# Reordering TensorE's work ahead of a top-1 expert gather, and summing 0/1 masks in bf16

**Profiler page.** How to read it: one execution, slowest core, us unless ns; L and a number is a source line. 1 busy time by engine, 2 the same in 40 slices (tenths; PEclk the granted TensorE clock), 3 DMA queues, 4 the chain that set the end, 5 groups by cost and what they waited for, 6 DMA issues and landing times.

```text
span 501.5 us, 7786 instructions
## 1 busy us (share of the span) xinstructions
PE 455.6 (91%) x3075; PEld 281.7 (56%) x3080; DVE 280.1 (56%) x588; ACT 220.8 (44%) x442; POOL 111.9 (22%) x98
## 2 busy tenths in 40 slices
PE   6999999889999899987999999989889989899986
PEld 3534434485776445676754775765345544666552
DVE  3656785446555664787225663653567752465561
ACT  3155566332212164444233324532378755467460
POOL 1300000310101012554000006000255551394300
PEclk9999999979999999999899999999999999899999
DMA  8800000360000000000000002000011110111000
GB/s 297 338 2 1 2 1 0 109 215 0 2 1 0 1 0 2 0 2 2 1 0 0 1 2 84 1 1 0 1 21 23 23 21 15 30 23 22 1 21 22
DMA packets 5493, 16.17 MB, mean 32 GB/s; under 512 B 1489, under 2 KB 2386, under 8 KB 4946
## 3 DMA queue, kind: packets, MB, share of 16 engines
q1 hardware_dynamic: 5458, 15.68, 10.0%
HBM read 13.06 MB, written 0.52 MB: 27 GB/s over the span
## 4 chain that ended last, share of the span: by engine, by line
PE 67%; DVE 18%; issue 6%; ACT 4%; POOL 3%; DMA 1%; SPq 0%; DVEq 0%; ACTq 0%; POOLq 0%
PE PS L537 58%; PE PS L798 2%; PE PS L1160 2%; DVE mxd L2173 2%; DVE mx L1747 2%; DVE wmoe L1740 2%; POOL rstd L2376 2%; PE PS L565 2%; ACT wmoe L1581 1%; DVE keys L1865 1%; DMA cols<-cols_dram 1%; PE PS L626 1%; ACT PT L1414 1%; DVE PS L2166 1%; POOL wmoe L2406 1%
## 5 line engine op out<-in xcount | busy, mean ns | idle before, releaser
L2376 POOL TENSOR_TENSOR rstd<-veps,mhalf 128x4 f32<-128x4 f32 x16 | 16.4, 1034 | 241.5 <-DVE veps L1685 241.5
L537 PE MATMUL PS<-PTB,keys 128*64 128x128 f32 (+3 forms) x384 | 41.2, 377 | 0.0
L1581 ACT ACTIVATE wmoe<-PS,mxd 128x512 f32<-128x512 f32 (+3 forms) x64 | 33.2, 535 | 4.7 <-DVE mxd L2173 4.5
L1593 ACT COPY PTB<-PS 128x768 f32<-128x768 f32 (+1 forms) x24 | 20.9, 873 | 23.8 <-PE PS L1160 23.6
L1865 DVE TENSOR_REDUCE keys<-PS 128x9 f32<-128x693 f32 x32 | 26.5, 871 | 8.6 <-PE PS L537 8.6
L537 PE MATMUL PS<-cst 128*128 128x512 f32 (+2 forms) x66 | 30.0, 566 | 0.4 <-DVE x L1705 0.4
L537 PE MATMUL PS<-va,PT 128*128 128x72 f32 (+2 forms) x224 | 28.4, 277 | 0.9 <-ACT PT L1414 0.9
L537 PEld LDWEIGHTS PS<-PTB,keys 128*64 128x64 f32 (+2 forms) x384 | 20.7, 145 | 14.5 <-issue 11.6
L1359 ACT ACTIVATE sq<-PS 128x512 f32<-128x512 f32 x16 | 9.6, 599 | 43.0 <-PE PS L537 43.0
L537 PEld LDWEIGHTS PS<-va,PT 128*128 128x128 f32 (+1 forms) x224 | 26.4, 191 | 3.0 <-ACT PT L1414 2.0
L537 PE MATMUL PS<-keys,PTB 32*128 32x231 f32 (+2 forms) x448 | 27.1, 327 | 0.3 <-DVE wmoe L1761 0.3
(11 more groups left out here) (349 smaller groups left out, 954.5 us busy)
## 6 DMA issues: line engine op xcount, KB each, us to landing
wmoe<-w_dram SPq DMA_DIRECT2D x2, 2048.0 KB, 12.1
den<-wmoe SPq DMA_DIRECT2D x28, 64.0 KB, 2.3
wa<-wa_dram SPq DMA_DIRECT2D x4, 256.0 KB, 13.2
wlate<-ew_dram SPq DMA_DIRECT2D x2, 512.0 KB, 5.7
wd<-wd_dram SPq DMA_DIRECT2D x1, 1024.0 KB, 9.1
wlate<-wm_dram SPq DMA_DIRECT2D x1, 1024.0 KB, 4.7
cst<-const_dram SPq DMA_DIRECT2D x1, 754.5 KB, 8.0
cst<-const_dram SPq DMA_DIRECT2D x1, 551.0 KB, 5.5
```

Of the source, the lines that this page charges most:

```text
L537: return nc.tensor.matmul(o, l, r, start=start, stop=stop, skip_group_check=True)
L1581: A_(PR[n % 2][:, z, to:to + (t + 1) * 128], PS[:, ring_banks("turn", n).start + z, to:to + (t + 1) * 128], ACT.Exp, bias=mxd[:, n % 2, k, ...
L1593: nc.scalar.copy(PTR[n % 2][:, :, 0:width], PS[:, 4:6, 0:width]).then_inc(S("d_turned"), 1)
L2376: g.tensor_tensor(rstd[:, b, :], veps[:, b, :], mhalf[:], ALU.pow).then_inc(S("ln_rstd"), 1)
```

**Old kernel.**

| what | value |
| --- | --- |
| time, median of 3 | 501.42 us (500.17 to 501.61) |
| the profiled execution's own time | 503.28 us |
| its span in the profile | 501.5 us |
| mean granted TensorE clock | 0.986 |
| TensorE busy | 455.6 us, 91% of the span |
| VectorE busy | 280.1 us, 56% |
| ScalarE busy | 220.8 us, 44% |
| GpSimd busy | 111.9 us, 22% |
| chain of waits that ended last | TensorE 67%, VectorE 18%, issue 6%, ScalarE 4% |

**Computes.**

```python
logits = x_flat @ router_w                       # 1024 x 8
probs = softmax(logits); expert_idx = argmax(probs)
gate = take_along_axis(probs, expert_idx)
onehot = one_hot(expert_idx, 8)
pos = take_along_axis(cumsum(onehot, axis=0) - 1.0, expert_idx)   # rank inside the expert
keep = pos < C
expert_in[expert_idx, pos] += x_flat * keep      # gather by expert and rank
hidden = gelu(einsum('ecd,edf->ecf', expert_in, w1))
expert_out = einsum('ecf,efd->ecd', hidden, w2)
y = expert_out[expert_idx, pos] * (gate * keep)
```

**Modification.**

1. The keys of the third context and the first half of its values move up, ahead of the wait for the expert masks. The keys go to bank 1 instead of 6. ScalarE's part of it moves up likewise.
2. The products that sum 0/1 masks read the upper bf16 half of each f32 (`exact`), here and in the last layer's "ranks".
3. The turnings of slots and gates stand inside the gather, after tiles 1 and 4, slots first. Before, the gates' stood ahead of the gather and the slots' after tile 1. VectorE's sums for the gates and its placing of values are spread between the later masks.
4. The last tile of the gather does all of bank 0, then all of bank 1, and each half is signalled by itself. The experts 0 to 3 wait only for bank 0's half.

```diff
-KBANK = [4, 7, 6]
+KBANK = [4, 7, 1]
...
+            def exact(a):
+                return a.bitcast(BF16)[:, 1::2]
...
                 context_values(1, wa2, 0, 4)
+                context_keys(2, wa3, "bv3")
+                context_values(2, wa3, 0)
                 pe.wait_ge(S("moe_choice"), 2)
-                mm(PS[:, 0, 0:64], C("tri"), rt[:, 3, :], stop=False)
+                mm(PS[:, 0, 0:64], exact(C("tri")), exact(rt[:, 3, :]), stop=False)
                 for t in range(1, NT):
-                    last = mm(PS[:, 0, 8 * t:64], C("ones"), rt[:, 3, 0:64 - 8 * t], start=False, stop=(t == NT - 1))
+                    last = mm(PS[:, 0, 8 * t:64], exact(C("ones")), exact(rt[:, 3, 0:64 - 8 * t]), start=False, stop=(t == NT - 1))
                 last.then_inc(S("moe_cum"), 1)
                 pe.wait_ge(S("moe_htok"), 2)
                 context_values(1, wa2, 1)
-                context_keys(2, wa3, "bv3")
-                for b in range(B):
-                    context_values(2, wa3, b)
+                context_values(2, wa3, 1)
...
                 pe.wait_ge(S("at_k_placed"), 2)
-                pe.wait_ge(S("moe_choice"), 3)
-                turned(6)
-
-                for t in range(NT):
+                for t in range(NT - 1):
                     pe.wait_ge(S("moe_G"), t + 1)
                     pe.wait_ge(S("moe_parts"), (1, 4)[t // TB])
-                    for n, part in enumerate(hparts):
+                    for n in range(3):
                         for k in range(2):
-                            last = mm(...)
+                            last = gathered(t, n, k)
                     last.then_inc(S("moe_gathered"), 1)
                     if t == 1:
+                        turned(5)
+                    elif t == 4:
+                        pe.wait_ge(S("moe_choice"), 3)
                         pe.wait_ge(S("moe_bcopied"), 2)
-                        turned(5)
+                        turned(6)
+                pe.wait_ge(S("moe_G"), NT)
+                for k in range(2):
+                    for n in range(3):
+                        last = gathered(NT - 1, n, k)
+                    last.then_inc(S("moe_gathered"), 1)
 
                 arrived(pe, "w1", "w2")
                 pe.wait_ge(S("at_v_placed"), 4)
-                pe.wait_ge(S("moe_ein"), 2)
                 pe.wait_ge(S("moe_bcopied"), 4)
+                pe.wait_ge(S("moe_ein"), 1)
...
+                    if e == E // 2:
+                        pe.wait_ge(S("moe_ein_high"), 1)
...
# ScalarE
                 A_(rt[:, 2, :], rt[:, 1, :], ACT.Exp).then_inc(S("moe_exp"), 1)
+                context(2, "bk3", ACT.Tanh, "bo3")
                 act.wait_ge(S("moe_parts"), 2)
                 nc.scalar.copy(hparts[1][:, T:N], left_h[1]).then_inc(S("moe_parts"), 1)
-                context(2, "bk3", ACT.Tanh, "bo3")
-                for n, to in enumerate((gateb, destb)):
+                for n, to in enumerate((destb, gateb)):
...
-                act.wait_ge(S("moe_gathered"), NT)
-                nc.scalar.copy(ein[:, 512:1024], PS[:, 1, :]).then_inc(S("moe_ein"), 1)
+                act.wait_ge(S("moe_gathered"), NT + 1)
+                nc.scalar.copy(ein[:, 512:1024], PS[:, 1, :]).then_inc(S("moe_ein_high"), 1)
...
# VectorE
-                dve.wait_ge(S("moe_exp"), 1)
-                link(v.tensor_reduce(r8t[:, 7, :], v3(rt[:, 2, :]), AX.X, ALU.add))
-                v.reciprocal(r8t[:, 6, :], r8t[:, 7, :]).then_inc(S("moe_choice"), 1)
                 less_high(1).then_inc(S("moe_parts"), 1)
                 dve.wait_ge(S("moe_cum"), 1)
...
                     if t == 1:
-                        for b in range(B):
-                            for z in range(2):
-                                place_values(1, b, z)
+                        place_values(1, 0, 0)
+                        place_values(1, 0, 1)
+                    elif t == 2:
                         dve.wait_ge(S("moe_parts"), 3)
                         less_middle(1)
-                    elif 3 <= t < 7:
-                        place_values(2, *divmod(t - 3, 2))
-                dve.wait_ge(S("moe_gathered"), NT)
-                v.tensor_copy(ein[:, 0:512], PS[:, 0, :]).then_inc(S("moe_ein"), 1)
-                dve.wait_ge(S("moe_bcopied"), 4)
-                for e in range(E):
+                        dve.wait_ge(S("moe_exp"), 1)
+                        link(v.tensor_reduce(r8t[:, 7, :], v3(rt[:, 2, :]), AX.X, ALU.add))
+                        v.reciprocal(r8t[:, 6, :], r8t[:, 7, :]).then_inc(S("moe_choice"), 1)
+                    elif t == 4:
+                        place_values(1, 1, 1)
+                        place_values(2, 0, 0)
+                    elif 3 <= t < NT - 1:
+                        place_values(*{3: (1, 1, 0), 5: (2, 0, 1), 6: (2, 1, 0)}[t])
+                place_values(2, 1, 1)
...
+                dve.wait_ge(S("moe_gathered"), NT)
+                v.tensor_copy(ein[:, 0:512], PS[:, 0, :]).then_inc(S("moe_ein"), 1)
+                dve.wait_ge(S("moe_bcopied"), 2)
+                for e in range(E):
+                    if e == 1:
+                        dve.wait_ge(S("moe_gathered"), NT + 1)
+                    sent(e)
```

More of the change, by code:

```diff
@@ L933, in turned, with gathered @@
                     last.then_inc(S("moe_slots"), 1)
+                def gathered(t, n, k):
+                    return mm(PS[:, k, :], hparts[n][:, t * 128:(t + 1) * 128], GB[:, t % 2, k * 512:(k + 1) * 512],
+                              start=(t == 0 and n == 0), stop=(t == NT - 1 and n == 2))
                 pe.wait_ge(S("at_k_placed"), 2)
-                pe.wait_ge(S("moe_choice"), 3)
-                turned(6)
-                for t in range(NT):
+                for t in range(NT - 1):
                     pe.wait_ge(S("moe_G"), t + 1)
                     pe.wait_ge(S("moe_parts"), (1, 4)[t // TB])
-                    for n, part in enumerate(hparts):
+                    for n in range(3):
                         for k in range(2):
-                            last = mm(PS[:, k, :], part[:, t * 128:(t + 1) * 128], GB[:, t % 2, k * 512:(k + 1) * 512],
-                                      start=(t == 0 and n == 0), stop=(t == NT - 1 and n == 2))
+                            last = gathered(t, n, k)
                     last.then_inc(S("moe_gathered"), 1)
                     if t == 1:
+                        turned(5)
+                    elif t == 4:
+                        pe.wait_ge(S("moe_choice"), 3)
                         pe.wait_ge(S("moe_bcopied"), 2)
-                        turned(5)
+                        turned(6)
[4 more added lines that the diff above has]
+                    last.then_inc(S("moe_gathered"), 1)
                 arrived(pe, "w1", "w2")
                 pe.wait_ge(S("at_v_placed"), 4)
-                pe.wait_ge(S("moe_ein"), 2)
                 pe.wait_ge(S("moe_bcopied"), 4)
+                pe.wait_ge(S("moe_ein"), 1)
                 def up(e):
@@ L1201, in sparse @@
                     elif s == "ranks":
-                        mm(PS[:, 7, 0:64], C("tri"), selT[:, 0, :], stop=False)
-                        mm(PS[:, 7, 0:64], ident, selT[:, 1, :], start=False, stop=False)
+                        mm(PS[:, 7, 0:64], exact(C("tri")), exact(selT[:, 0, :]), stop=False)
+                        mm(PS[:, 7, 0:64], exact(ident), exact(selT[:, 1, :]), start=False, stop=False)
                         for t in range(1, TB):
-                            last = mm(PS[:, 7, 16 * t:64], C("ones"), selT[:, 0, 0:64 - 16 * t], start=False, stop=(t == TB - 1))
+                            last = mm(PS[:, 7, 16 * t:64], exact(C("ones")), exact(selT[:, 0, 0:64 - 16 * t]), start=False, stop=(t == TB - 1))
                     elif s == "gather":
@@ L1714, in place_values @@
                 n, first = len(full), VFIRST[a] * 128
-                dve.wait_ge(s_("values"), before(2, "values") + b + 1)
+                dve.wait_ge(s_("values"), before(2, "values") * (b + 1))
                 v.tensor_tensor(VA[a][:, b, z, 0:n, 0:64],
@@ L2015, in moe, with sent @@
                     if t == 1:
-                        for b in range(B):
-                            for z in range(2):
-                                place_values(1, b, z)
+                        place_values(1, 0, 0)
+                        place_values(1, 0, 1)
+                    elif t == 2:
                         dve.wait_ge(S("moe_parts"), 3)
                         less_middle(1)
-                    elif 3 <= t < 7:
-                        place_values(2, *divmod(t - 3, 2))
-                dve.wait_ge(S("moe_gathered"), NT)
-                v.tensor_copy(ein[:, 0:512], PS[:, 0, :]).then_inc(S("moe_ein"), 1)
-                dve.wait_ge(S("moe_bcopied"), 4)
-                for e in range(E):
+                        dve.wait_ge(S("moe_exp"), 1)
[7 more added lines that the diff above has]
+                place_values(2, 1, 1)
```

(2 more changed lines are left out.)

**Estimate beforehand.** TensorE was taken to bound the kernel. From 501.4 us, 6.5 us on the path to the first expert and 0.6 us in the last layer gave 494.3; a few tenths of slips made it 494.8 us, range 493.2 to 498.4.

**Outcome.** Run time went down by 1.4%.

The kernel after takes 494.49 us (median of 6, 492.06 to 496.68), and the kernel before beside it 501.48 us (median of 6, 500.17 to 503.05). The ratio is 0.9855 with a 95% interval of 0.9828 to 0.9883: 7.0 us, or 1.4%, faster. The profiled execution of the kernel after took 496.68 us with a span of 494.9 us, so its span is 6.6 us shorter than before's 501.5.

What follows compares the result with a forecast made beforehand.

Steps and rivals of the forecast that it cites:

- The bf16 sums: First layer's rank sums ahead of the gather: under 1 us instead of 3.58 us, one pass replacing two slow ones.
- The early context: TensorE's idle 1.74 us before the rank sums: third context's keys and first half, about 1.3 us at full clock, fill it.
- The gather: Between ranks and experts: can start near 108.0 us instead of 114.9; first expert near 120.5 instead of 127.1.
- Doing the last tile bank by bank: End of the gather: cutting the last tile by banks hides VectorE's copy of 0.69 us behind three matmuls.
- Moving the turning of the gates into the gather: Gather holds both turnings: 10.2 + 2.1 us, ending at 120.3; added VectorE work fits under 1.27 us a tile or slips tenths.
- The last layer's sums: Last layer's ranks: 10 instructions, spaced 0.11 us, fall to 5 short ones, about 0.6 us on a full TensorE.
- the clock's: Rank sums onward: TensorE stays busier, so the clock should hold, after about 0.50 from 105 to 112 us before.
- the 0.5 us set aside for slips: Whole kernel: a few tenths of slips raise the summed 494.3 us to the forecast 494.8 us.
- The rival that I had named: Low clock comes all the same, perhaps later: 3.5 us lost, time near 498 us; no chance of its own given.

**Why the prediction was right, and what its terms measured.**

I had said that the kernel is bound by TensorE from the rank sums to the first expert, that four edits there shorten that path by 6.5 us, that 0.6 us more falls in the last layer, and that the time becomes 494.8 us. It became 494.49 us. The main cause of the 7.0 us is that the path from the second residual to the first expert got shorter, in two parts: 3.4 us at the same clock (30.14 us with the old code at full clock, 26.76 us with the new), and about 2.4 us because fewer executions lose the clock there. The 2.4 us are what two unused matmuls alone gave, put into the stretch of 1.74 us in which TensorE stood idle ahead of the rank sums (the idle stretch): 498.96 us against 501.33. The last layer gives 0.86 us. Together 6.7 of the 7.0.

The 3.4 us, all from one execution each, in which the clock was full from the second residual to the first expert (the stage):

| the stage of the kernel | us |
| --- | --- |
| code before in this stage (another profile than the one of before, with the last layer's sums changed) | 30.14 |
| the same with two unused matmuls in the idle stretch | 30.15 |
| bf16 sums | 28.57 |
| bf16 sums and early third context | 27.57 |
| whole change | 26.76 |
| whole change, sums in f32 | 27.67 |
| whole change, third context late | 27.77 |

- The bf16 sums were to need under 1 us. Eight of them are followed after 0.22 us. Alone they take 1.57 us off the stage. With the context early they take off only 0.91: 1.59 us of sums (1.81 less 0.22), less about 0.68 us that TensorE then waits for the first mask, which VectorE makes from the sums in five short steps and one long one. The Trainium skill, "TensorE: Matmul & The Clock Gate", section "Weight-path perf modes — Fast Weight Load (FWL) and DoubleRow", says that weights that are not f32 load by a faster way where there are 128 of them. The trace agrees: a load took 98 ns in bf16 and 186 to 192 ns in f32, both at full clock.
- The early context was to fill the idle stretch with about 1.3 us of work. The work took 1.7 us (103.54 to 105.25 us) and left 0.20 us idle, and the stage became 1.0 us shorter, because the wait of 0.68 us for the first mask took the rest back.
- The gather was to start near 108.0 us and the first expert near 120.5. They started near 108.5 and at 121.00, and with the 0.57 us taken off by which the whole stage began later in that execution, 107.9 and 120.4: both as forecast.
- Doing the last tile bank by bank was to hide a copy of 0.69 us. TensorE's wait ahead of the experts fell from 0.98 to 0.23 us, so 0.75.
- Moving the turning of the gates into the gather, with VectorE's sums for the gates moved behind the first masks, gave 0.06 us: the gather started 0.60 us earlier, because VectorE started its first mask 0.63 us earlier, and took 0.54 us longer, with one more turning of 0.87 us in it. No run moved the two apart.
- The last layer's sums were to save 0.6 us and saved 0.86: I took 0.11 us for each of the five that go, and the five bf16 ones that stay are through in 0.28 us instead of five times 0.11.

The step that held least well is the clock's. I took the low clock of the one profile of before as part of the code, to be removed whole by keeping TensorE busy; it cost 33.41 - 30.14 = 3.3 us there. Filling the idle stretch does protect the clock, but whether the clock falls differs from execution to execution, and the code changes how often. A second profile of the unchanged stage, with the same idle stretch, kept full clock. A low stretch of 7 us lowers the mean clock of an execution by 0.007 (7 x 0.5 / 500), so the mean clocks give a rough count for the many executions without a profile:

| idle stretch | sums | executions with a mean clock of 0.989 or less |
| --- | --- | --- |
| there | f32 (code before in this stage) | 25 of 27 |
| there | bf16 | 6 of 13 |
| filled | f32 or bf16 | 2 of 24 |

The count is rough because the mean clock does not say where the clock was low, and other stages lose theirs too. The eight profiles show it: of the seven with full clock in the stage, six were at half clock for 3 to 7 us between 419 and 427 us, and one of these, with a mean clock of 0.993, ran 7 us of its last layer at half clock:

```profile
419.50:426.50 7.00, 6.24 (x73) 4.96 (x74) 2.00 (x3) 1.17 (x2) 0.07 (x1) 0.51 0.00 0
```

So an execution at 0.990 to 0.993 may have lost its clock in the stage or elsewhere. The cleanest pair is the two unused matmuls against the kernel before beside them: 2 of 10 against 15 of 15.

The median of the mean clock is 0.988 before and 0.993 after. That is 6.0 and 3.5 us lost, so about 2.5 us of the gain, in agreement with the 2.4 us that two unused matmuls gave in the idle stretch when nothing else was changed. So that the sum of 494.8 us came within 0.3 us was in part luck, by errors of opposite sign: 3.3 us of clock were booked where 2.4 to 2.5 come on the median, while the work removed from the stage was worth 3.4 us and not 3.2 (6.5 less 3.3), the last layer gave 0.86 and not 0.6, and the 0.5 us set aside for slips was not needed. The rival that I had named, a low clock that comes all the same and perhaps later, came true in part in the profiled execution: 3.5 us at half clock behind the experts, which cost 1.6 us, while another of before was absent there, which gave back 1.3.

The Trainium skill, "TensorE: Matmul & The Clock Gate", section "What's actually happening", says that the gate follows how busy TensorE has been lately, and that what it watches does not start anew with the kernel, so that one kernel meets it differently from run to run. By that rule the same stage could keep or lose its clock, which is what its two traces show.

What stays open: why bf16 sums with the idle stretch in place lower the count of low clocks. In the profile of before the clock was 1.00 from 104.0 to 104.5 us, 0.90 to 105.0 and 0.50 to 105.5, so it fell at about the start of the sums (104.87), when f32 or bf16 had hardly made a difference yet. It is open too whether the change has a part in the new low stretch behind the experts: of the six profiles of the experiments, none shows it.

**What to carry to other kernels.**

Look at the granted clock of a stage in more than one execution before it is booked as a gain: here one profile showed 3.3 us that another profile of the same stage did not, and the mean clock of each timed execution told the odds. Fill a TensorE wait with work that is due anyway; it gains twice, once by the work (1.0 us here) and once by the clock (2.4 us here). Before moving work out of the way of a consumer, ask what the consumer waits for next and what the work costs at its new place: the gather began 0.60 us earlier and took 0.54 us longer.

**What the runs showed of the hardware.**

- An idle stretch of 1.74 us of TensorE was followed by 7 us at half clock in one execution (of the kernel before) and by full clock in another (the same instructions there, only the last layer's sums changed), with a DMA share of 0.93 to 1.02 in both.
- Low stretches of 3 to 7 us came at other places of the program too, in seven of eight profiles, and differed in place and length between executions.
- Two unused matmuls in that idle stretch made the whole kernel 2.4 us faster (498.96 against 501.33 us).
- An f32 product of 128 x 128 by up to 64 columns took two instructions and 0.23 us at full clock (1.81 us from the start of eight to the next instruction), the same in bf16 0.03 us (0.22 us for eight): 8 times less for 0/1 data that bf16 holds without loss.
